# Two layers of cross attention: layer 0's weighings in two groups of six, eight constants loaded later, one maximum operation for two heads

### What does this kernel compute?

```python
# layer 0: ternary weights, layer norm, biases
xn = layer_norm(x, ln_gamma, ln_beta)
q = xn @ bit_quant(Wq).T + bq
k = context @ bit_quant(Wk).T + bk
v = context @ bit_quant(Wv).T + bv
...
scores = jnp.einsum('bqhd,bkhd->bhqk', q, k) * SCALE
probs = jax.nn.softmax(scores, axis=-1)
out = jnp.einsum('bhqk,bkhd->bqhd', probs, v).reshape(B, T, C)
x = residual + (out @ bit_quant(Wo).T + bo)
# layer 1: the same context, RMS norm, no biases, no scale
q, k, v = split_heads(normed @ wq), split_heads(ctx @ wk), split_heads(ctx @ wv)
scores = jnp.einsum('bhqd,bhkd->bhqk', q, k)
attn = jax.nn.softmax(scores, axis=-1)
out = x + (attn @ v) @ wo
```

### Which lines change?

Layer 0's twelve weighings stand in two groups of six units; the score units and the pieces of layer 1's projections around them are put in another order, on ScalarE too. The exponentials of layer 1's first two units wait for the slots that layer 0's units 6 and 7 held. The second copy of a bias (four transfers) and a column of ones (four transfers) are loaded after layer 0's first gathers. One reduction takes the maxima of two heads that lie in two neighbouring banks.

```diff
@@ -327,12 +327,11 @@
 
             load_w1(0, wk1)
             sp.wait_ge(setup_ones, 1)
-            for j in range(4):
-                for rows in (32 * j, 32 * j + 16):
-                    sp.dma_start(bvp[rows:rows + 16, :], bv[j]).then_inc(const_in, 16)
-            with nc.allow_non_contiguous_dma(reason="64 single numbers, once"):
+            def load_bv(first):
                 for j in range(4):
-                    sp.dma_start(low_rows[32 * j + 16:32 * j + 32, :], ones[0:16, 0:1]).then_inc(const_in, 16)
+                    sp.dma_start(bvp[32 * j + first:32 * j + first + 16, :], bv[j]).then_inc(const_in, 16)
+
+            load_bv(0)
             sp.dma_start(nwp[:], norm_w).then_inc(const_in, 16)
             sp.dma_start(bob[0:T, :], bo.broadcast_to([T, C])).then_inc(const_in, 16)
 
@@ -446,6 +445,10 @@
             gather_queries0(0)
             load_w1(1, wq1)
             load_x(1)
+            load_bv(16)
+            with nc.allow_non_contiguous_dma(reason="64 single numbers, once"):
+                for j in range(4):
+                    sp.dma_start(low_rows[32 * j + 16:32 * j + 32, :], ones[0:16, 0:1]).then_inc(const_in, 16)
             rows0(0)
             load(1)
             body(None, 0, 1)
@@ -706,7 +709,7 @@
 
                 def w0(u):
                     if n is not None:
-                        for i in range(u, u + 4):
+                        for i in range(u, u + 6):
                             weigh(0, i, n)
 
                 def w1(u):
@@ -730,29 +733,28 @@
                 v1(4, 0)
                 s0(4)
                 s0(5)
-                w0(0)
-                s0(6)
                 v1(4, 1)
                 if b is not None:
                     transpose_max1(b)
+                s0(6)
                 s0(7)
-                v1(5, 0)
+                w0(0)
+                s0(8)
+                s0(9)
                 if m is not None:
                     transpose_x(0, m)
-                s0(8)
-                s0(9)
-                w0(4)
+                v1(5, 0)
                 s0(10)
                 s0(11)
                 if b is None:
                     queries0(m)
                 v1(5, 1)
+                k1(0, (0,))
                 s1(0)
                 s1(1)
-                w0(8)
+                w0(6)
 
                 s1(2)
-                k1(0, (0,))
                 s1(3)
                 if b is not None and m is not None:
                     queries0(m)
@@ -943,6 +945,8 @@
                 act.wait_ge(s_full[layer], b * 12 + u + 1)
                 if u >= NPROB:
                     act.wait_ge(prob_used[layer], b * 12 + u - NPROB + 1)
+                elif layer == 1 and u < 2 and b < LAST:
+                    act.wait_ge(prob_used[0], b * 12 + 12 + NPROB + u + 1)
                 nc.scalar.activation(prob[0:rows, u % NPROB, :], sps[0:rows, u % 2, 0:G], ACT.Exp,
                                      scale=SCALE1 if layer else SCALE0).then_inc(exp_done[layer], 1)
 
@@ -981,7 +985,7 @@
                         rsqrt(0, m)
                     if u == 3 and b is not None:
                         values1(3, b)
-                    if u == 6 and b is not None:
+                    if u == 5 and b is not None:
                         values1(4, b)
                         row_max1(b)
                     if u == 9 and m is not None:
@@ -990,6 +994,8 @@
                         split_ctx_hi(m, 1 - parity)
                 if b is not None:
                     values1(5, b)
+                if b is not None and n is not None:
+                    output0(0, n)
 
                 for u in range(12):
                     if b is not None:
@@ -1001,13 +1007,14 @@
                             key_tile0(0, m)
                         if u == 7 and b is not None:
                             key_tile0(1, m)
-                    if n is not None and u in (2, 3):
-                        if b is None and u == 3:
-                            key_tile0(0, m)
-                            key_tile0(1, m)
-                        output0(u - 2, n)
-                        if b is None and u == 3:
-                            w1_part(2)
+                    if b is None and u == 2:
+                        output0(0, n)
+                        key_tile0(0, m)
+                        key_tile0(1, m)
+                    if n is not None and u == 3:
+                        output0(1, n)
+                    if b is None and u == 3:
+                        w1_part(2)
                     if b is not None and n is not None and u == 4:
                         key_tile(1, 0, 1.0, 0.0, n)
                     if n is not None and u == 9:
@@ -1151,15 +1158,19 @@
                 taken(dve, f"q1.{half}", b)
                 nc.vector.tensor_copy(qh1[:, half, :, :], q32[:, half, :, :]).then_inc(qh1_ready, 1)
 
-            def row_max(layer, i, b):
-
-                dve.wait_ge(max_full[layer], b * H + i + 1)
+            def two_row_maxima(layer, i, b):
+
+                dve.wait_ge(max_full[layer], b * H + i + 2)
                 if layer:
                     at = ROWS1[i]
-                    bank = row_bank1(at)
+                    heads = slice(at, at + 2)
+                    banks = (ops, mps)[(at - 12) // 2] if at >= 12 else (mps, sps)[at % 4 // 2]
                 else:
-                    at, bank = 4 * (i % 4) + i // 4, row_bank(i % 4)
-                nc.vector.tensor_reduce(mx[layer][0:T, at:at + 1], bank, AX.X, ALU.max).then_inc(max_done[layer], 1)
+                    at = 4 * (i % 4) + i // 4
+                    heads = slice(at, at + 5, 4)
+                    banks = (mps, sps)[i % 4 // 2]
+                nc.vector.tensor_reduce(mx[layer][0:T, heads], banks[0:T, :, 0:S], AX.X, ALU.max
+                                        ).then_inc(max_done[layer], 2)
 
             def normalise0(i, b):
 
@@ -1259,8 +1270,8 @@
 
             def maxima(layer, heads, b):
                 if b is not None:
-                    for h in heads:
-                        row_max(layer, h, b)
+                    for h in heads[::2]:
+                        two_row_maxima(layer, h, b)
 
             def output0_hi(i, n):
                 dve.wait_ge(o32_0_ready, n * 2 + i + 1)
```

### Where does the old version spend its time?

The page is one execution under the profiler, slowest core; times in us unless marked ns, Lnnn a source line. Parts: engine busy times, 40 slices in busy tenths (PEclk is TensorE's granted clock), DMA queues, the critical chain, the costliest instruction groups (busy, mean ns, idle before and its releaser), DMA issues.

```text
span 1528.0 us, 50721 instructions
## 1 busy us (share of the span) xinstructions
PE 1487.3 (97%) x20548; PEld 1060.5 (69%) x20548; DVE 1078.0 (71%) x2787; ACT 1116.9 (73%) x2501; POOL 920.4 (60%) x1036
## 2 busy tenths in 40 slices
PE   4799999999999999999999999999999999999997
PEld 2477667777667777667777667777667777667765
DVE  7676777676777676777676777676777676777653
ACT  4577777777777777777777777777777777777773
POOL 4366656656656665656656656666656656656643
PEclk9899999999999999999999999999999999999999
DMA  6533343333343333343333343332343333343211
GB/s 150 139 69 67 61 80 75 66 72 66 61 80 74 67 72 68 60 80 74 67 72 66 62 80 73 68 72 64 64 80 73 68 72 67 60 81 72 56 33 33
DMA packets 167208, 109.34 MB, mean 72 GB/s; under 512 B 82058, under 2 KB 166146, under 8 KB 166978
## 3 DMA queue, kind: packets, MB, share of 16 engines
q1 hardware_dynamic: 166978, 106.12, 34.0%
HBM read 21.32 MB, written 3.67 MB: 16 GB/s over the span
## 4 chain that ended last, share of the span: by engine, by line
PE 95%; DVE 2%; ACT 1%; issue 1%; DMA 0%; POOL 0%; POOLq 0%; ACTq 0%
PE proj L545 16%; PE proj L531 16%; PE ops L643 12%; PE proj L678 6%; PE sps L617 6%; PE sps L612 6%; PE ops L636 5%; PE proj L557 5%; PE sps L618 5%; PE mps L479 3%; PE mps L573 3%; PE proj L496 2%; PE mps L586 2%; PE sps L586 1%; PE ops L496 1%; PE proj L664 1%
## 5 line engine op out<-in xcount | busy, mean ns | idle before, releaser
L1386 POOL TENSOR_TENSOR KA<-k,KA 64x375 f16<-64x375 f32 x512 | 470.4, 919 | 318.4 <-ACT k L889 290.9
L946 ACT ACTIVATE prob<-sps 128x448 f32<-128x448 f32 (+1 forms) x768 | 396.7, 548 | 71.2 <-PE sps L612 38.4
L888 ACT ACTIVATE KA<-proj 64x375 f16<-64x375 f32 x512 | 244.8, 478 | 150.3 <-PE proj L531 147.2
L1162 DVE TENSOR_REDUCE mx<-mps 112x1 f32<-112x375 f32 x512 | 255.9, 541 | 118.8 <-PE mps L586 65.7
L1162 DVE TENSOR_REDUCE mx<-sps 112x1 f32<-112x375 f32 x448 | 222.7, 539 | 19.8 <-PE sps L586 19.8
L643 PE MATMUL ops<-V,prob 128*64 128x65 f32 (+3 forms) x6144 | 199.8, 221 | 0.0
L643 PEld LDWEIGHTS ops<-V,prob 128*64 128x64 f32 (+3 forms) x6144 | 186.5, 130 | 14.0 <-issue 6.3
L617 PE MATMUL sps<-qA,KA 128*128 128x112 f16 x1536 | 192.8, 214 | 3.5 <-DMA qB<-mT 2.4
L618 PE MATMUL sps<-qB,KB 128*128 128x112 f16 x1536 | 191.8, 214 | 0.0
L617 PEld LDWEIGHTS sps<-qA,KA 128*128 128x128 f16 x1536 | 146.8, 98 | 38.8 <-issue 14.0
L531 PE MATMUL proj<-ctxh,wh 128*128 128x375 f16 x512 | 167.3, 327 | 0.5 <-ACT k L889 0.5
(11 more groups left out here) (139 smaller groups left out, 3209.8 us busy)
## 6 DMA issues: line engine op xcount, KB each, us to landing
KB<-KA SPq DMA_DIRECT2D x64, 384.0 KB, 5.6
qA<-qh SPq DMA_DIRECT2D x128, 112.0 KB, 2.5
K<-kh SPq DMA_DIRECT2D x64, 192.0 KB, 5.1
ctx<-in_ctxT SPq DMA_DIRECT2D x32, 375.0 KB, 5.8
q<-qh SPq DMA_DIRECT2D x64, 112.0 KB, 3.0
KR<-kh SPq DMA_DIRECT2D x128, 48.0 KB, 2.0
K<-kl SPq DMA_DIRECT2D x32, 192.0 KB, 5.0
x<-in_x SPq DMA_DIRECT2D x32, 112.0 KB, 2.2
```

The costliest lines, as they stand in the source:

```text
L888: nc.scalar.activation(KA[r, 2 * t + half, 0:S], bank[r, 0:S], ACT.Copy)
L946: nc.scalar.activation(prob[0:rows, u % NPROB, :], sps[0:rows, u % 2, 0:G], ACT.Exp, scale=SCALE1 if layer else SCALE0).then_inc(exp_done[ ...
L1162: nc.vector.tensor_reduce(mx[layer][0:T, at:at + 1], bank, AX.X, ALU.max).then_inc(max_done[layer], 1)
L1386: nc.gpsimd.tensor_tensor(out, a, hi, ALU.subtract).then_inc(done, 1)
```

### How fast was the old version?

| what | value |
|---|---|
| median of three runs | 1529.82 us (1529.06 to 1529.88) |
| the profiled execution | 1529.84 us |
| its span | 1528.0 us, mean granted clock 0.993 |
| TensorE matmul (PE) busy | 1487.3 us, 97% |
| ScalarE (ACT) busy | 1116.9 us, 73% |
| VectorE (DVE) busy | 1078.0 us, 71% |
| GpSimd (POOL) busy | 920.4 us, 60% |
| chain that ended last | PE 95%, DVE 2%, ACT 1% |
| stretch 700 to 747 us | PE 47.00 us busy, ACT 35.70 us, DVE 33.57 us |

### Did it help?

New time over old: 1.0059, so slower.

The kernel became slower: 1538.55 us (median of five runs, 1537.74 to 1539.68) beside 1529.82 us, ratio 1.0059 with a 95% interval of 1.0045 to 1.0073. The profiled execution took 1538.82 us, its span is 1537.0 us.

What follows compares the result with a forecast made beforehand. TensorE was taken to set the pace where the change acts, with ScalarE and VectorE feeding it with little to spare. Sum: 1529.8 - 9.3 + 8 - 0.8 = 1527.7 us, say 1528 us; range 1519 to 1535 us.

Steps and rivals of the forecast that it cites:

- The switch into and out of the weighing: TensorE, 32-column weighings: a group costs about 0.29 us beside its work; two groups for three save 32 x 0.29 = 9.3 us.
- What the chain gives back: Normalisation, scaling, exp units 4 and 5, layer 1's score 7: keeps that score or 0.1 us after; returns 8 of 9.3 us.
- the way to the other side: Slower case: the chain binds in full, ending 0.15 us later in each of 30 batches, plus 4.5 us, so 1533.5 us.
- The later start: Chain behind layer 0's last weighings: these end at about 732.5 and not 732.3, so it starts 0.2 us later.
- The chain's tie: Layer 1's score unit 7 at 738.33 was already released by ScalarE in the kernel before.
- a chain that doesn't bind: Faster case: the chain up to layer 1's score unit 7 doesn't bind, giving 1520 us.
- the wait at score 7 of layer 0: TensorE reaches score unit 7 at about 725.84, needs the exp ending at 725.97, and waits some 0.15 us.
- The paired maximum: VectorE's row maxima: takes about 0.06 us off each pair, off the path.
- the wait behind the constants: Kernel start: row scores wait 0.81 us beyond the values for queued transfers; moving eight ends that, 0.8 us less.

### Why was the prediction wrong?

The forecast was 1528 us, in a range of 1519 to 1535 us, with slower by over 0.2% as the least likely outcome at 0.26. Measured were 1538.55 us, above the range. The main cause of the loss is the chain that begins where layer 0's last weighings end: VectorE's normalisation and ScalarE's scaling of the result, then layer 1's exponential 4, key tile and exponential 5, and then TensorE's score unit 7 of layer 1. In the kernel before that score was released 0.05 us before TensorE came to it. The change ends the last weighings 0.31 us later in the batch, the chain hands that on, and the score starts 0.31 us later; a batch takes 46.19 us in place of 45.87 us. With ScalarE's scaling moved behind exponential 4, which takes one exponential out of the chain, and all else of the change left as it is, the kernel took 1531.5 us and a batch 45.94 us; the same move in the kernel before brought nothing (1528.5 us).

- **The switch into and out of the weighing was right in kind and too large.** I put 0.29 us on each group and 9.3 us on 32. The two traces give 0.23 us: three groups took 2.73 us with 0.10 us of way in each, two take 2.60 us. That is 7.4 us. The Trainium skill, in "TensorEngine Tiling (Array Packing)", Key Properties, says that changing the tiling mode drains TensorE; the 0.10 us before and the 0.17 to 0.18 us behind the loads of each group agree.
- **What the chain gives back is the step that failed.** I had named the chain, found its tie in the trace and put its later start at 0.2 us, but said that it keeps score 7 "where it is or 0.1 us after", and let it give back 8 of 9.3 us. These two don't fit: with the score where it was nothing of the 9.3 us is left, and 0.1 us after costs 3 us more. The chain doesn't give back a share of the saving: once it is the pacer, TensorE's saving no longer enters, and the batch takes what the chain takes. It took 0.32 us a batch more, so over 30 batches all of the saving and 9.5 us besides. I had that case in its mildest form, as the way to the other side, with 0.15 us a batch and 1533.5 us.
- **The later start was undersized, 0.31 and not 0.2 us.** The key tile of 0.48 us stands ahead of the last weighings, as I said, but the group saves 0.23 us and not 0.29 us. Ahead of the weighings' end the kernel before waited 0.19 us for exponentials and the changed one waits 0.26 us: 0.18 us at score 7 of layer 0 (I said 0.15 us) and 0.08 us at scores 8 and 9. So it is 0.48 - 0.23 + 0.07 = 0.32 us. The terms that I had written down, 0.48 us of key tile and 0.15 us of wait less 0.29 us of group, already give 0.34 us; the 0.2 us leaves the wait out. With the key tile put back behind the last weighings these started 0.20 us earlier, TensorE no longer waited at score 7 of layer 1, and the kernel took 1533.0 us.
- **The chain's tie was not turned into a bound.** ScalarE's exponential 5 ended 0.1 us ahead of the score that needs it, and a score that waits for it starts 0.055 us after its end. A start of the chain that is later by more than the 0.05 us between the two arrives at the score, less these 0.05 us. The 0.1 us could be read from the trace of the kernel before.
- **With the chain out, the saved group still isn't seen.** For a chain that doesn't bind the forecast had 1520 us, with the wait at score 7 of layer 0, which it had named, left out; measured are 1531.5 us. With the scaling moved the batch takes 45.94 us, 0.08 us over the kernel before, and the trace shows why: TensorE waits 0.47 us for exponentials (in three places) where it waited 0.19 us. That these waits alone eat the saving is read from the trace and not shown by a run. Moving the context's conversion to take one of them out ended at 1556.9 us for another reason, told below.
- **The paired maximum was right.** Some 0.06 us of VectorE's time for a pair, off the path: alone it made 1529.2 us beside 1529.4 us.
- **VectorE's normalisation got longer, which the forecast left out.** In 16 batches of the changed kernel the last multiplication of its second half takes 0.42 to 0.71 us in place of 0.39 us, and each time it ends 0.25 us after a GpSimd subtraction that runs beside it; in the kernel before that never happened. A batch without it takes 46.14 us, one with it 46.19 to 46.47 us. The longer multiplications add up to 1.3 us, a part of the 9.5 us.
- **The start was about right for the row scores, and its worth in the time is open.** I forecast 0.8 us for the wait behind the constants, and the first row scores come 1.0 us earlier. The maxima of the first batch are turned 1.9 us earlier, but TensorE reached its faster pace 5 us sooner in that execution; beside an execution of the old start with the faster pace as early (31.58 us) the lead is 0.45 us. With groups and order alone, and the constants in front, the kernel took 1539.6 us, which doesn't stand clear of 1538.6 us.

### What carries over to other kernels?

Where an engine is busy all the time and another engine's result arrives in the same tenth of a microsecond, there are two pacers: work out for both what a change does, and take the later one, not a share of each. Group small operations of one mode only as far as the loop behind them stands it, because a larger group hands over its results later and all at once; what waits for the end of the last group starts later by whatever was put in front. The cheapest cure is the order on the engine that waits: here one exponential put into ScalarE's idle time ahead of the scaling was worth 7 us, which brought the kernel back to about where it had been (1531.5 beside 1529.4 us) and not below.

### What did the runs show of the hardware?

A VectorE operation can take three and a half times as long because of what GpSimd does at that moment. The multiplication that ends the normalisation (128x224, both inputs and the output in SBUF) took 0.39 us at the median. With the context's conversion placed one unit later it took 1.39 us in the batch shown, and 0.84 us in the mean over all 64 of them; every second of these ends the first half's normalisation, which nothing disturbs (0.39 us):

```profile
L1186 DVE TENSOR_TENSOR wraw<-wraw 128x224 f32<-128x224 f32 x64 | 53.7, 840 | 2.2
```

In the batch shown it had started 0.48 us after a GpSimd subtraction of 1.62 us and ended 0.25 us after that one's end, as if it had stood still until then. The changed kernel itself has the same in small:

```profile
736.57 1.61 POOL L1397 TENSOR_TENSOR ctxl<-ctx,ctxh 128x750 f16<-128x750 f32 x1 [2.24 <-ACT ctxh L969]
738.00 0.42 DVE L1186 TENSOR_TENSOR wraw<-wraw 128x224 f32<-128x224 f32 x1
```

Here it ended 0.24 us after GpSimd. In every one of the 16 long cases of the changed kernel, and of the 30 with the conversion placed later, the multiplication ended 0.25 us after the subtraction, whether it took 0.42 us or 1.58 us; where 0.39 us led beyond that point, it took 0.39 us. The Trainium skill, in "SBUF — State Buffer", Who interferes with whom, says that a VectorE instruction with two SBUF inputs contends with a GpSimd instruction that reads SBUF, and that it is an exclusive lock, so that the order of issue decides who waits; the trace agrees. An operation on the critical chain can so be hit by a move on a third engine. Here it was ScalarE's conversion, moved by one place, that shifted GpSimd's start: the batch went from 45.94 to 46.82 us.

TensorE's pace early in the run also differs from one execution to the next. After two waits of TensorE for VectorE (3.9 to 4.1 us and 2.0 us, in all kernels) the matmuls of 375 columns start 0.31 us apart (1.2 GHz) until 29.4 us in the kernel before and until 24.1 us in the changed kernel, and 0.16 us apart (2.4 GHz) from then on; in the kernel before with ScalarE's scaling moved, which does the same work in that stretch, the faster pace came at 24.0 us too. The maxima of the first batch were turned at 33.07, 31.13 and 31.58 us. The granted clock of the stretch from 20 to 24 us doesn't tell this: it reads 1.00 in the kernel before and 0.50 in the changed kernel, while the same matmuls of 256 columns took 0.42 us each in both. So single rows of the first 40 us don't measure a change to a tenth of a microsecond.
